# Edge histogram of a vision tower: one-hot columns laid out with the edges innermost, and four partial histograms

### What is the reference?

```python
src = jnp.concatenate([edge_index[0], loops])
dst = jnp.concatenate([edge_index[1], loops])
a_src = (h * att_src).sum(-1)
a_dst = (h * att_dst).sum(-1)
e = jax.nn.leaky_relu(a_src[src] + a_dst[dst], negative_slope=0.2)
...
agg = jax.ops.segment_sum(msg, dst, num_segments=M)
```

```python
final_scores, pk_idx = jax.lax.top_k(score, FINAL_TOPK)
final_indices = jnp.take_along_axis(index, pk_idx, axis=-1)
final_scores = jax.nn.softmax(final_scores, axis=-1)
```

### What was edited?

The one-hot tiles are laid out as (digit value, edge) instead of (edge, digit value), so the 46 edges are innermost; the table of digit values is written out once in that shape. TensorE reads a column of such a tile with a stride of 46 elements. The low digits become the stationary operand (32 columns), the high digits the moving one (33 columns), and the matmuls take the four column tiles of the array in turn, so that four partial histograms of 32 rows arise in 128 partitions. At the end they are copied out and added by one matmul with a folded identity. A batch is weighed after 2 of 5 steps (18 in all) instead of 2 of 3 (30).

```diff
-        hot_hi = sb("hot_hi", [128, 2, LC, HIGH], BF16)
-        hot_lo = sb("hot_lo", [128, 2, LC, LOW], BF16)
+        hot_hi = sb("hot_hi", [128, 2, HIGH, LC], BF16)
+        hot_lo = sb("hot_lo", [128, 2, LOW, LC], BF16)
+        digit_of = sb("digit_of", [128, HIGH, LC], BF16)
+        parts = sb("parts", [128, HIGH])
+        fold = sb("fold", [128, LOW])
+        psP = ps("p", [128, 512])[:, 0:HIGH]
...
                 for i in range(LC):
-                    mm = M(psH, hot_hi[:, k % 2, i, :], hot_lo[:, k % 2, i, :], start=False, stop=False, skip_group_check=True)
+                    at = i % 4 * LOW
+                    mm = M(psP[at:at + LOW, :], hot_lo[:, k % 2, :, i], hot_hi[:, k % 2, :, i], start=False, stop=False, skip_group_check=True, tile_position=(0, at))
                 mm.then_inc(s["hot_used"], 1)
-                if k % 3 < 2:
+                if k % 5 % 2:
                     keys_of.weigh(pe, 1)
-            M(psH, zero, zero[:, 0:LOW], start=False, stop=True).then_inc(s["hist"], 1)
+            M(psP, zero, zero[:, 0:HIGH], start=False, stop=True).then_inc(s["hist"], 1)
+            pe.wait_ge(s["parts_saved"], 1)
+            M(psH, parts[:, :], fold[:, :], start=True, stop=True).then_inc(s["folded"], 1)
...
+            V.tensor_copy(digit_of[:, :, :], digit.unsqueeze(2).to_broadcast([128, HIGH, LC]))
+            link(V.tensor_copy(fold[:, :], ident[:, 0:LOW]))
+            for c in range(1, 4):
+                link(V.tensor_tensor(fold[:, :], fold[:, :], ident[:, c * LOW:(c + 1) * LOW], ALU.add))
             dve.wait_ge(loaded, 32)
...
-                    last = V.tensor_tensor(to[:, k % 2, :, :], digits[:, d, k * LC:(k + 1) * LC].unsqueeze(2).to_broadcast([128, LC, n]),
-                                           digit[:, 0:n].unsqueeze(1).to_broadcast([128, LC, n]), ALU.is_equal)
+                    last = V.tensor_tensor(to[:, k % 2, :, :], digits[:, d, k * LC:(k + 1) * LC].unsqueeze(1).to_broadcast([128, n, LC]),
+                                           digit_of[:, 0:n, :], ALU.is_equal)
                 last.then_inc(s["hot"], 1)
             dve.wait_ge(s["hist"], 1)
+            V.tensor_copy(parts[:, :], psP).then_inc(s["parts_saved"], 1)
+            dve.wait_ge(s["folded"], 1)
             V.tensor_copy(hist[:, :], psH).then_inc(s["hist_saved"], 1)
```

More of the change, by code:

```diff
@@ L1123, in best_keys, with edge_histogram @@
         of.scored(tiles[-1] + 1)
-def edge_histogram(nc, tag, src, dst, loaded, digit, zero, key, hist, keys_of):
+def edge_histogram(nc, tag, src, dst, loaded, digit, zero, ident, key, hist, keys_of):
     L = key.shape[1]
     steps = -(-L // LC)
-    with phase(nc, tag, "digit_chain", "hot", "hot_used", "hist", "hist_saved") as (s, sb, ps):
+    with phase(nc, tag, "digit_chain", "hot", "hot_used", "hist", "parts_saved", "folded", "hist_saved") as (s, sb, ps):
         srcf = sb("srcf", [128, L])
         digits = sb("digits", [128, 2, steps * LC], BF16)
-        hot_hi = sb("hot_hi", [128, 2, LC, HIGH], BF16)
-        hot_lo = sb("hot_lo", [128, 2, LC, LOW], BF16)
+        hot_hi = sb("hot_hi", [128, 2, HIGH, LC], BF16)
[4 more added lines that the diff above has]
+        psP = ps("p", [128, 512])[:, 0:HIGH]
         psH = ps("h", [128, 512])[0:HIGH, 0:LOW]
@@ L1139, in _ @@
             M = nc.tensor.matmul
-            M(psH, zero, zero[:, 0:LOW], start=True, stop=False)
+            M(psP, zero, zero[:, 0:HIGH], start=True, stop=False)
             for k in range(steps):
@@ L2169, in tower @@
             own, head_col, count = bsb("own", [128, 8]), bsb("head_col", [128, 1]), bsb("count", [TP, PK, PK], BF16)
-            digit, zero = bsb("digit", [128, HIGH], BF16), bsb("zero", [128, HIGH], BF16)
+            digit, zero = bsb("digit", [128, HIGH], BF16), bsb("zero", [128, 128], BF16)
             with ExitStack() as first:
@@ L2251, in tower @@
             after_keys(1)
-            edge_histogram(nc, "f2_hist", src, dst, edges, digit[:, :], zero[:, :], key, hist, keys)
+            edge_histogram(nc, "f2_hist", src, dst, edges, digit[:, :], zero[:, :], ident, key, hist, keys)
             catch_up(nc, "keys_all2", keys, 3)
```

### What does the profiler show before the change?

One profiled execution on the slowest core, in us unless ns is written; L12 is line 12 of the kernel. 1 busy time (PEld: TensorE's weight loads), 2 busy tenths in 40 slices (PEclk: granted clock), 3 DMA queues, 4 the chain that ended last, 5 costly groups with the idle time before them and its releaser, 6 DMA issues. The chain is left out here.

```text
span 2749.3 us, 35899 instructions
## 1 busy us (share of the span) xinstructions
PE 1785.8 (65%) x13318; PEld 1399.3 (51%) x13318; DVE 1420.0 (52%) x3621; ACT 668.8 (24%) x1395; POOL 1150.7 (42%) x1157
## 2 busy tenths in 40 slices
PE   2788664287477457785365755765497685674588
PEld 1677443156355445665364755654397432353444
DVE  3444236724823741447826956322674786466544
ACT  2222023223223121332122000212200285243312
POOL 3110000677777777777777888773100000000000
PEclk9766665565565556555555555556599588755579
DMA  5200000121122112212121111220000001000000
GB/s 182 88 31 0 8 1 1 42 53 53 49 53 53 51 51 53 53 50 52 48 82 45 42 43 41 52 52 23 1 1 2 0 1 38 1 1 1 1 1 4
DMA packets 42302, 96.50 MB, mean 35 GB/s; under 512 B 20206, under 2 KB 22958, under 8 KB 40729
## 3 DMA queue, kind: packets, MB, share of 16 engines
q0 software_dynamic: 33280, 68.22, 9.5%
q1 hardware_dynamic: 5432, 23.82, 2.4%
q10 hardware_dynamic: 3425, 2.27, 0.3%
HBM read 93.97 MB, written 0.27 MB: 34 GB/s over the span
## 5 line engine op out<-in xcount | busy, mean ns | idle before, releaser
L326 POOL DMA_INDIRECT beside_got<-in_f_table,beside_idxT x1040 | 1074.5, 1033 | 476.2 <-issue 314.5
L339 PE MATMUL beside_sums<-beside_spread,beside_got 128*128 128x8 f32 x2080 | 424.5, 339 | 276.2 <-DMA beside_got<-in_f_table,beside_idxT 257.1
L339 PEld LDWEIGHTS beside_sums<-beside_spread,beside_got 128*128 128x128 f32 x2080 | 415.6, 302 | 295.0 <-issue 288.0
L351 ACT COPY beside_f_kv<-beside_sums 128x40 f32<-128x40 f32 (+2 forms) x143 | 30.1, 211 | 669.9 <-PE beside_sums L339 669.9
L1467 PE MATMUL f_edges_c<-f_edges_hot 128*104 128x260 bf16 x960 | 111.5, 280 | 30.9 <-DVE f_edges_hot L1517 30.7
L1467 PEld LDWEIGHTS f_edges_c<-f_edges_hot 128*104 128x104 bf16 x960 | 110.0, 130 | 32.5 <-DVE f_edges_hot L1517 31.5
L1944 PE MATMUL tok_c<-tok_pt,tok_xt 128*128 128x32 f32 x512 | 104.3, 386 | 10.1 <-ACT tok_pt L1983 10.1
L1944 PEld LDWEIGHTS tok_c<-tok_pt,tok_xt 128*128 128x128 f32 x512 | 103.2, 315 | 12.1 <-ACT tok_pt L1983 12.1
L1185 DVE TENSOR_TENSOR f_hist_hot_hi<-f_hist_digits,beside_digit 128x1518 bf16<-128x1518 bf16 x45 | 78.0, 1734 | 58.5 <-PE f_hist_h L1144 58.5
L1885 POOL COPY tok_xr<-images 128x512 f32<-128x512 f32 x56 | 42.5, 808 | 140.8 <-PE tok_s L1928 140.5
L1673 PE MATMUL f_gat_banks<-f_gat_z,f_gat_hp 104*32 104x260 f32 x320 | 78.1, 399 | 19.2 <-DVE f_gat_z L1763 19.2
(11 more groups left out here) (504 smaller groups left out, 3672.4 us busy)
## 6 DMA issues: line engine op xcount, KB each, us to landing
beside_got<-in_f_table,beside_idxT POOLq DMA_INDIRECT x1040
images<-in_x SPq DMA_DIRECT2D x8, 2048.0 KB
w_f_w<-in_f_w SPq DMA_DIRECT2D x1, 1536.0 KB
beside_src<-in_f_src SPq DMA_DIRECT2D x1, 1024.0 KB
beside_dst<-in_f_dst SPq DMA_DIRECT2D x1, 1024.0 KB
w_tok_wv<-in_tok_wv SPq DMA_DIRECT2D x1, 512.0 KB
w_a_wkv<-in_a_wkv ACTq DMA_DIRECT2D x1, 512.0 KB
w_f_keys<-in_f_keys ACTq DMA_DIRECT2D x1, 512.0 KB, 3.3
```

The source lines that it names most:

```text
L326: pool.indirect_dma_start(out=self.got[:, n % RING * BT + k, :], out_offset=None, in_=self.table, in_offset=bass.IndirectOffsetOnAxis(ap=s ...
L339: mm = self.nc.tensor.matmul(self.sums[:, (j * BT + k) * 8:(j * BT + k + 1) * 8], self.got[:, n % RING * BT + k, :], self.spread[:, (n * B ...
L351: self.nc.scalar.copy(self.kv[:, :, n * BT:(n + count) * BT], self.sums[:, 0:count * BT * 8].rearrange("p (n h) -> p h n", h=8)).then_inc( ...
```

### How fast was the old version?

| what | value |
|---|---|
| time, median of 3 runs | 2746.67 us (2746.04 to 2751.43) |
| the profiled execution: time / span | 2751.31 / 2749.3 us |
| busy share PE / DVE / ACT / POOL | 65% / 52% / 24% / 42% |
| gathers on POOL (L326), 1040 of them | 492 to 1882 us of the span |
| histogram matmuls (L1144), 2070 of them | 1517 to 1729 us |
| weighing matmuls (L339), 2080 of them | 532 to 1887 us |
| weighing matmuls' wait for gathered rows, whole span | 257.1 us in 69 waits |

### What happened to the run time?

Change in run time: -1.1%.

The changed kernel took 2716.99 us, median of 4 runs (2709.55 to 2721.88), against 2746.9 us before (2746.04 to 2751.43): a ratio of 0.9885, 95% interval 0.9856 to 0.9915, or some 30 us less. Its profiled execution took 2709.55 us with a span of 2707.6 us.

The account below looks back on a forecast made before the run. GpSimd's gathers were taken to set the end: their histogram loss falls from 45 to 24 us, saving 21, with some 2 us of setup and fold against and a few us for gaps in favour, giving 2724 us, range 2704 to 2742.

Parts of the forecast that it names:

- the bound: Around the change, gathers of the key table on GpSimd set the end; only gathers that come sooner bring it nearer.
- a shorter histogram turns mostly into waiting: Before the last group: the hundred microseconds won in the histogram become mostly a longer wait for gathers.
- The one-hot instruction: VectorE in the histogram: with edges innermost, about 0.9 us per one-hot instruction, 80 us in all.
- The histogram was forecast at 109 us: TensorE bounds the histogram: 68 + 18 x 2.28 = 109 us, so it ends about 100 us earlier.
- The mis-sized term: Gathers in the histogram: if their loss goes with VectorE's busy time, it falls from 45 to 24 us, saving 21.
- gaps between shorter instructions: VectorE's one-hot instructions in the histogram: a few us in the change's favour for gaps between them.
- the added setup and the fold: Setup and fold that the change adds to the histogram: some 2 us against the saving.
- The way to a slower kernel: Histogram: TensorE reads strided columns three times as slowly, about 240 us; ring fills, gathers stop, near 2790 us; slower 0.07.
- a shorter histogram by itself brings nothing: Histogram: shortening it does not by itself bring the end nearer; the 12 batches moved out are weighed later, at gathers' pace.

### Why was the prediction right, and which term was off?

The main cause: the path to the end is the stream of 1040 gathers on GpSimd, and VectorE's one-hot instructions held it up. The change made these instructions short, and the gathers' loss in the histogram (its time beyond 1.25 us for each gather) fell from 45 to 16 us. That is why the time fell from 2746.9 to 2716.99 us. With the one-hot instructions left out of the old kernel, the loss was gone and the time was 2696.29 us, 49 below the kernel before; with each of them merely cut into four, it was 2712.32 us, as good as the whole change.

- The prediction named the bound rightly: the gathers set the end, and a shorter histogram turns mostly into waiting. The histogram became 107 us shorter and the time fell by 30 us; TensorE's wait for gathered rows after the histogram grew from 35.2 to 77.6 us.
- The one-hot instruction was forecast at 0.9 us from a dense bf16 comparison in the trace, and took 0.92 to 0.95 us.
- The histogram was forecast at 109 us, bounded by TensorE, and took 105.5. That the numbers agree is luck: its matmuls took 48.6 us and not the old 68, 23 ns each in four column tiles instead of 33 in one, and the weighing 40.2 us. TensorE was busy for 86.6 us and waited the rest, for one-hot tiles and for gathered rows. As the gathers set the end, this miss changed little there.
- The mis-sized term: the prediction let the loss go with VectorE's busy time, 45 x 80/152 = 24 us. It measured 16 us, so the gain in the gathers was 29 us instead of 21, and the time 2717 us instead of 2724. A gather is held until the end of the VectorE instruction that runs when it starts (it ends 0.81 us after that), so the length of one instruction counts as well as their sum. In the kernel before, 88 gathers were held for 0.52 us each; in the changed one 43, for 0.37 us each. With the old instructions cut in four, VectorE was busy for 176 us instead of 152, and 117 gathers were held, but for 0.13 us each: the loss still fell to 16 us. With only the weighing reduced, VectorE did the same work in 145 us, and the loss was 33 us: 88 gathers were held, for 0.38 us each. The few microseconds that the prediction allowed for gaps between shorter instructions point the right way and are too few.
- Of the 2 us put down for the added setup and the fold, 1 us shows: from VectorE's first instruction for the histogram to its first matmul it took 21.6 us before and 22.7 after. The fold at its end runs beside the gathers.
- The way to a slower kernel that the prediction gave (TensorE reads the strided columns three times as slowly, the ring fills, the gathers stop, near 2790 us) is real, and the column tiles are what prevents it. With all matmuls in one column tile a strided one took 82 ns, 2.5 times the dense 33, the histogram took 208 us and not the 240 of the prediction, the gathers stood 96.7 us for a place in the ring, and the time was 2797.15 us; with the new layout alone, no tiles and the old weighing, it was 2756.27 us, slower than before.
- Weighing fewer batches in the histogram helped little. Alone it brought 8 us (2737.35 us), although the prediction had it that a shorter histogram by itself brings nothing: the gathers lost 12 us less in it; with layout and tiles in place, weighing the old number took 2716.43 us, within the intervals the same time.

In the Trainium skill, the page "SBUF — State Buffer", sections "Who interferes with whom" and "Summary: rules for kernel authors", says that a VectorE instruction with two inputs in SBUF contends with a GpSimd instruction that reads SBUF, and that the second to issue blocks until the first is done. The trace agrees: the one-hot instruction has two such inputs, a gather takes its row numbers from a tile in SBUF, and each of the 88 that met one in the kernel before ended 0.81 to 0.83 us after it. In the attention of the same kernel, where VectorE's instructions are 0.7 to 1.2 us long, the 31 gathers that started under one with two inputs in SBUF, at least 0.2 us ahead of its end, were all held in the same way; the 19 that started so under a `tensor_tensor` with one of its inputs in PSUM, and the 31 under a reduction of one input, took 0.94 to 0.96 us. The first of these sections reports that `tensor_tensor` was seen not to stall a DMA issued by GpSimd; for these indirect gathers it did (1292 ns instead of 944), and the measurement decides.

### What carries over to other kernels?

Where GpSimd issues gathers all through a kernel and they set the end, look at what VectorE runs beside them: long instructions with two inputs in SBUF hold each gather that starts under them, and cutting them into shorter ones can pay although VectorE then works longer (here, in the old layout, 33 us of 2746). An engine made faster beside such a stream gains only what the stream gains; read the stream's pace in each stretch, and check that the ring it fills never stands full. A layout that is dense for VectorE is strided for TensorE, so price both sides before taking it.

### What did the hardware show that was not expected?

Strided one-hot columns (46 elements, 92 bytes apart) cost a 32- to 33-column bf16 matmul 82 to 83 ns in one column tile, against 33 ns dense in the kernel before, all at a granted clock of 0.50 (1.2 GHz); taking the four column tiles in turn brought the strided ones to 23 ns, below the dense ones in one tile, at a granted clock of 0.52. "SBUF — State Buffer" of the Trainium skill, section "Door 1: The DMA port swizzle", says that SBUF has lines of 16 bytes and that each access which crosses to a new line pays a penalty; the single-tile runs agree. Which of the two operands costs the time, and how the four tiles hide it, no run here took apart.
